# A decoder layer: the start of the first self-attention batch is dealt anew

### What does this kernel compute?

```python
x = _layernorm(x + _L0_attn_ref(x, L0_attn_w_qkv, L0_attn_w_o), axis=-1)
x = _layernorm(x + _L0_xattn_ref(x, ctx_4096, ctx_4096, L0_xattn_Wq, L0_xattn_Wk, L0_xattn_Wv, L0_xattn_Wd), axis=-1)
x = _layernorm(x + _L0_ffn_ref(x, L0_ffn_w1, L0_ffn_mean_w1, ...), axis=-1)
# self-attention, per head
scores = jnp.where(causal, jnp.einsum('bhsd,bhtd->bhst', xq, keys) * scale, -jnp.inf)
probs = jax.nn.softmax(scores, axis=-1)
out = jnp.einsum('bhst,bhtd->bhsd', probs, values)
# values of the cross-attention, for all rows of the context
V = (v @ Wv.T).reshape(b, s, HKV, DV)
```

### What was edited?

- TensorE: value tile 14 is computed before the first two score products; the key products (0, 1, 0) and (0, 1, 1) move from before the first batch into its slot 0, and (0, 1, 2), (0, 1, 3) from slots 0 and 1 to slots 1 and 2.
- VectorE: the masks of slots 0 and 1 come ahead of the copy of value tile 12; the reciprocal of slot 0 comes ahead of the copy of tile 13; the low parts of the output weights 2 and 3 move into slots 5 and 6 of the first batch.
- ScalarE: the high parts of output weights 2 and 3 move from ahead of the first exponentials to slots 4 and 5 of the first batch; the wait for all spills moves from ahead of the first batch (ahead of the exponentials of slot 1) to the first write of `pT`, behind them; the second key copy of the first batch moves from slot 2 to slot 3.
- SyncE: the loads of output weights 2 and 3 (256 KB each) are issued after all spills, not after spill 9.

```diff
@@ -511,9 +511,6 @@
             x_load(1)
             for t in range(2 * NB):
                 spill(t)
-                if t == 9:
-                    wo_load(2)
-                    wo_load(3)
                 if t == 5:
                     for l in range(2):
                         q_spill(0, l)
@@ -525,6 +522,9 @@
                 if t == 9:
                     wk_load(1)
                     x_load(2)
+
+            wo_load(2)
+            wo_load(3)
 
             def row_load(b):
                 if b == 0:
@@ -857,7 +857,10 @@
                         self_out(b - 1, 2, NE)
                     if g == 4:
                         self_values(b, 0)
-                    if g < 2:
+                    if first:
+                        for k in {0: (0, 1), 1: (2,), 2: (3,)}.get(g, ()):
+                            key_part(0, 1, k)
+                    elif g < 2:
                         key_part(b, 1, 2 + g)
                     if b + 2 < NB:
                         if g == 2:
@@ -893,15 +896,13 @@
             project_kv(1)
             value_tile(12)
             value_tile(13)
+            value_tile(14)
             self_scores(0, 0)
             self_scores(0, 1)
             turn_queries(1)
-            value_tile(14)
             value_tile(15)
             for k in range(KT):
                 key_part(0, 0, k)
-            key_part(0, 1, 0)
-            key_part(0, 1, 1)
             for b in range(NB):
                 self_iteration(b)
             early_q_tile(2, 2, KT)
@@ -1263,6 +1264,9 @@
             def self_turned(b, g):
                 s = slot_of(b, g)
                 act.wait_ge(pT_ready, s + 1)
+                if s == 0:
+                    for i in range(4):
+                        act.wait_ge(v_out[i], 64)
                 if counted(2 * b + g // 4):
                     act.wait_ge(pv_ready, 2 * b + g // 4)
                 act.activation(pT[:, g % 4, :], bank[4 + g % 2][:, :], ACT.Copy).then_inc(pT_copied, 1)
@@ -1289,8 +1293,10 @@
                     if last and g == 7:
                         q_out(0, 1, True, 1)
                     self_turned(b, g)
-                    if g == 2:
+                    if g == (3 if first else 2):
                         key_out(b, 1)
+                    if first and g in (4, 5):
+                        wo_round(g - 2)
                     if g == 6 and not last:
                         key_out(b + 1, 0)
                     if last:
@@ -1309,13 +1315,9 @@
                 wo_round(c)
             qk_round(0, 0)
             qk_round(0, 1)
-            for c in (2, 3):
-                wo_round(c)
             exps(0, 0)
             qk_round(1, 0)
             key_out(0, 0)
-            for i in range(4):
-                act.wait_ge(v_out[i], 64)
             for b in range(NB):
                 self_iteration(b)
             q_out(0, 2, True)
@@ -2127,6 +2129,8 @@
                         inverse_sums(s + 1, (g + 1) % 4)
                     if b == NB - 2 and g == 2:
                         last_key_weights()
+                    if first and g in (5, 6):
+                        wo_rest(g - 3)
                     if g == 0 and not first:
                         heads_rest(b - 1)
                     if g == 3 and not first:
@@ -2181,15 +2185,13 @@
             value_out(11)
             rope_q(1)
             rope_kv(1)
-            value_out(12)
-            wo_rest(2)
-            wo_rest(3)
-            value_out(13)
             mask_and_max(0, 0, bank[2], SELF_SCALE)
             mask_and_max(1, 1, bank[3], SELF_SCALE)
+            value_out(12)
+            inverse_sums(0, 0)
+            value_out(13)
             qk_rest(1, 0)
             value_out(14)
-            inverse_sums(0, 0)
             value_out(15)
             for b in range(NB):
                 self_iteration(b)
```

### Where does the old version spend its time?

The page is one execution under the profiler, slowest core; times in us unless marked ns, Lnnn a source line. Parts: engine busy times, 40 slices in busy tenths (PEclk is TensorE's granted clock), DMA queues, the critical chain, the costliest instruction groups (busy, mean ns, idle before and its releaser), DMA issues.

```text
span 943.2 us, 15937 instructions
## 1 busy us (share of the span) xinstructions
PE 914.8 (97%) x4668; PEld 751.6 (80%) x4668; DVE 620.3 (66%) x2135; ACT 557.5 (59%) x1678; POOL 524.9 (56%) x501
## 2 busy tenths in 40 slices
PE   9988999998999999999999999999999999999996
PEld 6876777766688878888888888888877888888885
DVE  5645666676457565747656575675888888777657
ACT  5129888888545565665656565475566445555535
POOL 1416666655168465556556556554256498877513
PEclk9999999999999999999999999999999999999998
DMA  7686666763132232422424324142322233321102
GB/s 260 180 216 144 151 151 138 158 140 129 40 101 62 80 123 84 141 89 62 131 80 138 84 75 155 52 143 65 107 101 91 89 134 134 123 100 46 45 1 90
DMA packets 95668, 104.53 MB, mean 111 GB/s; under 512 B 6496, under 2 KB 70112, under 8 KB 94560
## 3 DMA queue, kind: packets, MB, share of 16 engines
q1 hardware_dynamic: 95424, 103.26, 37.7%
q10 hardware_dynamic: 160, 0.26, 0.1%
HBM read 90.92 MB, written 12.58 MB: 110 GB/s over the span
## 4 chain that ended last, share of the span: by engine, by line
PE 80%; DVE 6%; issue 5%; POOL 4%; ACT 3%; SPq 1%; DMA 1%; POOLq 0%; DVEq 0%; ACTq 0%
PE bank L654 15%; PE bank L656 15%; PE bank L655 15%; PE bank L925 5%; PE bank L987 4%; PE bank L986 4%; PE bank L984 4%; PE bank L1143 3%; PE bank L1145 3%; PE bank L1144 3%; PE bank L935 3%; POOL prob L1667 2%; PE bank L809 2%; ACT prob L1259 2%; PE bank L824 1%
## 5 line engine op out<-in xcount | busy, mean ns | idle before, releaser
L1667 POOL TENSOR_TENSOR prob<-prob,rinv 128x512 f32<-128x512 f32 x128 | 140.0, 1094 | 255.2 <-DVE rinv L2055 255.1
L1259 ACT ACTIVATE prob<-prob,nmax 128x128 f32<-128x128 f32 x512 | 199.7, 399 | 9.8 <-DVE nmax L2047 7.8
L2047 DVE CUSTOM_DVE_ANT_0 prob<-bank,consts 128x128 f32<-128x128 f32 x512 | 117.6, 286 | 47.0 <-issue 45.8
L654 PE MATMUL bank<-wd_h,aT_h 128*128 128x512 f32 x256 | 100.8, 394 | 3.5 <-DVE aT_l L2213 2.9
L2220 DVE TENSOR_TENSOR xs<-bank,xs 128x512 f32<-128x512 f32 x64 | 44.0, 688 | 87.1 <-PE bank L656 87.0
L1259 ACT ACTIVATION_READ_ACCUMULATOR prob<-prob,nmax 128x1 f32 x512 | 100.8, 197 | 0.0
L655 PE MATMUL bank<-wd_l,aT_h 128*128 128x512 f32 x256 | 99.7, 389 | 0.0
L656 PE MATMUL bank<-wd_h,aT_l 128*128 128x512 f32 x256 | 99.7, 389 | 0.0
L1344 ACT ACTIVATE aT_h<-bank 128x512 fp32r<-128x512 f32 x64 | 38.2, 597 | 85.0 <-PE bank L656 83.2
L2213 DVE TENSOR_TENSOR aT_l<-bank,aT_h 128x512 fp32r<-128x512 f32 x64 | 44.0, 688 | 38.5 <-ACT aT_h L1344 36.1
L925 PE MATMUL bank<-kT,qc 128*128 128x128 f32 x512 | 67.4, 275 | 0.0
(11 more groups left out here) (221 smaller groups left out, 2639.3 us busy)
## 6 DMA issues: line engine op xcount, KB each, us to landing
cw<-fw_dram SPq DMA_DIRECT2D x56, 192.0 KB, 2.8
cm<-fm_dram SPq DMA_DIRECT2D x56, 192.0 KB, 2.9
fw<-fw_dram SPq DMA_DIRECT2D x21, 512.0 KB, 3.9
fm<-fm_dram SPq DMA_DIRECT2D x21, 512.0 KB, 4.9
qS<-q_scratch SPq DMA_DIRECT2D x32, 256.0 KB, 4.9
wd_r<-wd_dram SPq DMA_DIRECT2D x32, 256.0 KB, 4.8
wraw<-wq_dram SPq DMA_DIRECT2D x12, 512.0 KB, 4.5
v_scratch<-v_st SPq DMA_DIRECT2D x16, 256.0 KB, 3.9
```

The lines of the kernel that those rows point to most:

```text
L654: pe.matmul(out, lh, rh, start=first, stop=False)
L1259: a = act.activation(prob[:, i, e, :], prob[:, i, e, :], ACT.Exp, bias=nmax[:, i, e:e + 1], scale=-1.0, accum_out=rsum[:, i, e:e + 1])
L1667: pool.tensor_tensor(prob[:, i], prob[:, i], bcast(rinv[:, i, :], P, True), ALU.mult)\
L2047: m = dve.tensor_tensor_reduce(prob[:, i, e, :], score_bank[:, bass.ts(e, P)], cmask, -scale, 3.4e38, ALU.add, ALU.min, nmax[:, i, e:e + 1])
```

### What were the times without the change?

| what | us |
|---|---|
| median of 3 runs (lowest, highest) | 946.83 (946.44, 946.91) |
| profiled execution: its time / its span | 944.98 / 943.2 |
| TensorE (PE) busy, of the span | 914.8 (97%) |
| VectorE (DVE) busy | 620.3 (66%) |
| ScalarE (ACT) busy | 557.5 (59%) |
| GpSimd (POOL) busy | 524.9 (56%) |
| chain that ended last: PE / DVE / issue / POOL / ACT | 80% / 6% / 5% / 4% / 3% |
| granted TensorE clock, mean | 0.995 |

### What happened to the run time?

The edit hardly moved the run time (-0.43%).

The changed kernel takes 942.39 us (median of 6 runs, 941.34 to 943.30) against 946.66 us (6 runs, 945.75 to 947.70): ratio 0.9957, 95% interval 0.9947 to 0.9967, or 4.27 us less. The profiled execution took 943.03 us, its span is 941.2 us.

The account below looks back on a forecast made before the run. TensorE, working nearly all of the span with unchanged matmuls, was taken as the bound, so only its losses around the first batch could return. 3.4 + 1.8 - 0.7 = 4.5 us faster gave 942.3 us, between 940.5 and 944.7.

Parts of the forecast that it names:

- 6.75 us of idle time and low clock: TensorE around the first batch: idle time of 5.03 us plus low clock of 1.72 us, the most that can return.
- The hole of 2.1 us ahead of the first scores, 3.4 us with its low clock: TensorE before the first scores: value tile 14 fills the hole, returning 1.69 us idle + 1.72 us low clock = 3.4 us.
- Exponentials of slot 1 some 5 us earlier, 1.8 us of the idle 3.34 us returned: First batch, 66 to 78 us: earlier exponentials and key products in slots 0 to 2 return about 1.8 us of TensorE idle.
- The roundings in slots 4 and 5, 0.7 us: First batch: two ScalarE roundings of 0.63 us, put where ScalarE has little room, cost 0.7 us.
- The way to a slower end: First batch: spills hold value copies, first `pT` write waits, roundings cost 1.26 us; about 949 us; slower by over 0.2%: 0.05.

### Why was the prediction right in time, and where a step was not?

**The time.** 942.3 us was forecast, between 940.5 and 944.7; 942.39 was measured, 4.27 us less than before. The balance behind it was that TensorE's work stays and only its losses around the first batch, 6.75 us of idle time and low clock, can come back, 4.5 us of them. In the trace after, the losses there are 0.18 + 1.00 + 0.56 + 0.66 = 2.40 us (58 to 62, 66 to 74, 78 to 82 us, all at full clock), so 4.35 us came back. The 6.75 us were not quite all: of the hole of 2.10 us ahead of the first scores the sum took the 1.69 us behind 54 us and left out the 0.4 us ahead of it, which came back too.

**The main cause.** The gain comes from the pacing of the first batch's first slots by ScalarE, which used to stand at the last spill. Before, output weights that landed by 59.4 us held VectorE and with it the copy of value tile 13, the masks, the exponentials of slot 0, the copies of tiles 14 and 15 and so the last spill, which landed at 69.03 us; the exponentials of slot 1 stood behind it and started at 69.22, 22.70 us after batch 1's key and value projection began. After, they start 17.16 us behind it, 5.54 us sooner, and the second batch comes 4.61 us sooner. Two undone edits show the way most clearly. With the wait for the spills alone put back ahead of the batch the kernel took 944.10 us and the second batch came 2.20 us later. With masks, slot 0's reciprocal and output weights together put back in their old order on VectorE, ScalarE and SyncE it took 944.53 us (an interval that still touches that of the change) and the second batch came 2.26 us later in the trace, although slot 1's exponentials were only 0.29 us later: TensorE then waited 2.22 us for slot 0, whose reciprocal stood behind a value copy. So both slots must be ready sooner. With wait, order and key products all put back (only tile 14 stays moved) the second batch came 4.32 us later and the kernel took 946.81 us, no better than before.

**The hole of 2.1 us ahead of the first scores, 3.4 us with its low clock: the step that missed.** The prediction took it as a term that comes back by itself. It does vanish, but value tile 14 moved alone in the kernel before gained nothing (946.81 against 946.17 us, ratio 1.0004): TensorE came to the batch earlier and waited 3.56 us there for slot 1, and the low clock came behind that hole instead. With the other edits made, the tile is worth 1.65 us in the trace (943.46 us with the tile put back, an interval that overlaps with that of the change), because the first key products then end sooner and ScalarE copies them ahead of slot 1's exponentials. The clock's share was not this edit's own either: with the tile put back the hole of 1.87 us left the clock at 1.00. So 3.4 us is right as a balance of TensorE's losses and wrong as the worth of that edit: the sum came out because all edits were made together.

**Exponentials of slot 1 some 5 us earlier, 1.8 us of the idle 3.34 us returned.** Both sizes hold: 5.54 us, and from 3.34 us in 66 to 78 us before to 1.56 us after, 1.78 us returned (a new wait of 0.18 us ahead of the first key products is not in this). The reason given, that TensorE waits there for slot 1, covers only a part. Of the 3.34 us, 0.78 us was a wait ahead of the batch for ScalarE's copy of the first keys, before slot 1:

```profile
67.39 0.47 PE L654 MATMUL bank<-cT_h,wk_h 128*128 128x512 f32 x1 [0.78 <-ACT kT L1197]
```

That wait went with the dealing of the key products: with them alone put back it is there again, 0.78 us. What the dealing is worth at the end is open: the second batch came 1.25 us later in that trace, but the time, 943.06 us, does not show it.

**The roundings in slots 4 and 5, 0.7 us.** TensorE's new hole in slot 6 is 0.66 us, and with the output weights put back it is gone. The mechanism is wider than was said: ScalarE's rounding delays the exponentials, and VectorE's low part lengthens GpSimd's normalisation from 1.04 to 1.40 us. The weights' move as a whole still gains 0.47 us in the trace; the time with it undone, 943.17 us, is too near that of the change to confirm it.

**The parts do not add.** Undone one at a time, tile, wait, order and key products cost 1.65 + 2.20 + 2.26 + 1.25 = 7.36 us in the traces, against 4.61 us for all together. Each guards the same few slots: take any one away and TensorE waits there, and in two of the cases its clock falls besides.

**The way to a slower end** was that copies and spills stay late and the first write of `pT` waits for them. They do not: with the wait at its old place the last spill had landed by 66.49 us, and in the changed kernel the write at 67.00 us shows no idle time. A wait of that kind, 0.49 us, is there only with the old order put back.

### What carries over to other kernels?

A hole in front of an in-order engine is worth filling only if the next thing it waits for also comes earlier: look up what that is and when it starts, and move that first. Put a wait on memory that is shared by two stages at the first instruction that writes it, not at the start of the stage. In an engine's queue, put what the next stage waits for (here the masks and slot 0's reciprocal) ahead of copies that only feed a chain of spills, and move work for later, like the splitting of weights, behind both; the runs here show the first (2.26 us with both undone) better than the second (0.47 us, in one trace).

### What did the runs show of the hardware?

- Holes of TensorE of about 2 us ended differently. Behind holes of 2.10 us (before), 2.19 us (wait put back), 2.22 us (order put back) and 3.56 us (tile 14 alone) the granted clock fell, in the lowest stretch of 4 us to 0.75, 0.57, 0.68 and 0.74; behind 1.87 us (tile 14 put back) it stayed at 1.00. At the low level (1.2 GHz, a granted clock of 0.50 in 57 to 60 us of the trace before) products of 512 columns follow each other in about 0.42 us (57.19 and 57.61 us) instead of the 0.23 us at 2.4 GHz. So a hole of some 2 us in the batch could cost TensorE nearly as much again: 1.7 us with the wait put back.
- A GpSimd normalisation took 1.40 us instead of 1.04 us in the two places of the first batch where VectorE subtracted two operands in SBUF beside it (slots 6 and 7, VectorE at 79.93 and 82.47 us), and 1.25 us beside a VectorE layer-norm scaling of 0.52 us in later batches. The Trainium skill, "GPSIMD Engine Reference", section "8. Key points", says that GpSimd shares its SBUF interfaces with VectorE and contends with instructions of two SBUF inputs; the 0.36 us here agree.
